# Two transformer layers with cross attention: context features split 128 and 64 with the second passes on the two row halves of the array, an earlier identity, and one copy moved to ScalarE

### Which function is being tuned?

```python
x = x + L0_xattn(layernorm(x), ctx)   # x: 2048 x 256, ctx: 1601 x 192, 16 heads of 64
x = x + L0_ffn(layernorm(x))          # 256 -> 1024, relu squared, 256, five spike steps
x = x + L1_xattn(layernorm(x), ctx)   # 16 heads of 16, then relu(out @ W1 + b1) @ W2 + b2
x = x + L1_ffn(layernorm(x))          # quantised gated network, 256 -> 768 -> 256

# L0_xattn: keys and values of the first 1597 rows of ctx, and a second, small
# attention over its last 4 rows with weights of its own
q = x @ Wq + lora(x)
k, v = ctx[:1597] @ Wk + lora(ctx[:1597]), ctx[:1597] @ Wv + lora(ctx[:1597])
out = softmax(q k^T / 8) v + softmax(q (ctx[1597:] @ Wk_ipa)^T / 8) (ctx[1597:] @ Wv_ipa)
out = out @ Wo + bo + lora(out)
# L1_xattn: the same context, biases, no lora: k = ctx @ Wk + bk, v = ctx @ Wv + bv
```

### What does the change do?

The context's features lie as 128 and 64 instead of 96 and 96. The 64 features are held twice, on partitions 0 to 63 and 64 to 127: of the weights by a second load, of the context by two VectorE copies ahead of the transposes. First passes use all 128 rows. Second passes use 64, by turns the lower and the upper half of the rows, and are issued together behind the first passes of their group (four units). The small attention's weights have zeros in the second copy, set by GpSimd. GpSimd builds the identities before it clears two other tiles. In the second attention ScalarE copies the block's result, not VectorE.

```diff
@@ tiles and loads
-        ctxT = sb("ctxT", [CH, 2, KCH * P])
+        ctxT = sb("ctxT", [P, 2, KCH * P])
-        wk, wv = sb("wk", [CH, 2, ID]), sb("wv", [CH, 2, ID])
-        wkc, wvc = sb("wkc", [CH, 2, D]), sb("wvc", [CH, 2, D])
+        wk, wv = sb("wk", [P, 2, ID]), sb("wv", [P, 2, ID])
+        wkc, wvc = sb("wkc", [P, 2, D]), sb("wvc", [P, 2, D])
+        REST = CD - P
+
+        def context_rows(tile, src, twice=True):
+
+            parts = [(tile[:, 0, :], src[0:P, :])]
+            for half in range(2 if twice else 1):
+                parts.append((tile[REST * half:REST * (half + 1), 1, :], src[P:CD, :]))
+            return parts
+
+        def half_of(k):
+            return slice(REST * (k % 2), REST * (k % 2) + REST)
+
...
@@ gpsimd
-            nc.gpsimd.memset(mem.ipaU[:], 0.0).then_inc(padded, 1)
-            nc.gpsimd.memset(downT[:], 0.0).then_inc(padded, 1)
             nc.gpsimd.memset(mem.ident[:], 0.0).then_inc(padded, 1)
             nc.gpsimd.memset(mem.identb[:], 0.0).then_inc(padded, 1)
-            pool.wait_ge(padded, 4)
+            pool.wait_ge(padded, 2)
             for ident in (mem.ident, mem.identb):
                 nc.gpsimd.affine_select(out=ident[:], in_=ident[:], compare_op=ALU.not_equal, fill=1.0, base=0,
                                         pattern=[[-1, P]], channel_multiplier=1).then_inc(consts, 1)
             nc.gpsimd.memset(mem.ones[:], 1.0).then_inc(consts, 1)
+            nc.gpsimd.memset(mem.ipaU[:], 0.0).then_inc(padded, 1)
+            nc.gpsimd.memset(downT[:], 0.0).then_inc(padded, 1)
...
+            pool.wait_ge(proj_out, U_KC)
+            nc.gpsimd.memset(wk[REST:P, 1, :], 0.0).then_inc(zeros_set, 1)
+            pool.wait_ge(zeros_set, 1)
+            pool.wait_ge(proj_out, U_VC)
+            nc.gpsimd.memset(wv[REST:P, 1, :], 0.0).then_inc(zeros_set, 1)
@@ vector, prologue
+            dve.wait_ge(ctx_in, 32)
+            for tiles, n in ((slice(0, KCH - 1), P), (slice(KCH - 1, KCH), rows_of(KCH - 1, CTX))):
+                nc.vector.tensor_copy(ctx_sb[0:n, tiles, CD:2 * P], ctx_sb[0:n, tiles, P:CD]).then_inc(up_and_context, 1)
@@ tensor, prologue
             pe.wait_ge(consts, 4)
-            pe.wait_ge(ctx_in, 32)
+            pe.wait_ge(up_and_context, 3)
...
+            def key_pieces(u0, weights, total):
+
+                for nb in range(KPIECES):
+                    at, w = key_piece(nb, total)
+                    free_bank(u0 + nb)
+                    nc.tensor.matmul(ps[:, (u0 + nb) % 8, 0:w], weights[:, 0, :], ctxT[:, 0, at:at + w], start=True, stop=False)
+                for nb in range(KPIECES):
+                    at, w = key_piece(nb, total)
+                    nc.tensor.matmul(ps[:, (u0 + nb) % 8, 0:w], weights[half_of(nb), 1, :], ctxT[half_of(nb), 1, at:at + w],
+                                     start=False, stop=True).then_inc(proj, 1)
+
             for p in range(PAIRS):
-                for nb in range(KPIECES):
-                    at, w = key_piece(nb, ORG)
-                    u = U_K + KPIECES * p + nb
+                key_pieces(U_K + KPIECES * p, wk[:, :, p * P:(p + 1) * P], ORG)
+            pe.wait_ge(l1_in, 16 * 8)
+            for c in range(DCH):
+                key_pieces(U_KC + KPIECES * c, wkc[:, :, c * P:(c + 1) * P], CTX)
+            for c0 in range(0, KCH, 2):
+                units = [(c, half) for c in range(c0, min(c0 + 2, KCH)) for half in range(2)]
+                for c, half in units:
+                    n, u = rows_of(c, CTX), U_V + 2 * c + half
                     free_bank(u)
-                    for i in range(2):
-                        last = nc.tensor.matmul(ps[:, u % 8, 0:w], wk[:, i, p * P:(p + 1) * P], ctxT[:, i, at:at + w],
-                                                start=(i == 0), stop=(i == 1))
-                    last.then_inc(proj, 1)
...
+                    nc.tensor.matmul(ps[0:n, u % 8, :], ctxT[:, 0, c * P:c * P + n], wv[:, 0, half * BLK:(half + 1) * BLK],
+                                     start=True, stop=False)
+                for c, half in units:
+                    n, u = rows_of(c, CTX), U_V + 2 * c + half
+                    nc.tensor.matmul(ps[0:n, u % 8, :], ctxT[half_of(half), 1, c * P:c * P + n],
+                                     wv[half_of(half), 1, half * BLK:(half + 1) * BLK], start=False, stop=True).then_inc(proj, 1)
...
+            def values1(chunks):
+
+                for c, u in chunks:
+                    n = rows_of(c, CTX)
+                    free_bank(u)
+                    nc.tensor.matmul(ps[0:n, bank_of(u), 0:D], ctxT[:, 0, c * P:c * P + n], wvc[:, 0, :], start=True, stop=False)
+                for c, u in chunks:
+                    n = rows_of(c, CTX)
+                    nc.tensor.matmul(ps[0:n, bank_of(u), 0:D], ctxT[half_of(c), 1, c * P:c * P + n], wvc[half_of(c), 1, :],
+                                     start=False, stop=True).then_inc(proj, 1)
@@ attention, vector (second attention only: own_sum is False there)
-                if not own_sum:
-
-                    dve.wait_ge(values_done, n * KCH + 2 * KCH)
-                    dve.wait_ge(attn_done, n + 2)
-                    nc.vector.tensor_copy(outs[:], ps[:, O_BANK, :]).then_inc(out_copied, 1)
@@ attention, scalar, at the end of a block
+                act.wait_ge(values_done, n * KCH + 2 * KCH)
                 if own_sum:
-                    act.wait_ge(values_done, n * KCH + 2 * KCH)
                     nc.scalar.copy(attn[:, bass.ds(n * BLK, BLK)], ps[:, O_BANK, :]).then_inc(out_copied, 1)
+                else:
+
+                    act.wait_ge(attn_done, n + 2)
+                    nc.scalar.copy(outs[:], ps[:, O_BANK, :]).then_inc(out_copied, 1)
```

More of the change, by code:

```diff
@@ L33 @@
 CTX, CD = 1601, 192
-CH = CD // 2
 IPA = 4
@@ L102, in prologue @@
         flat = mem.attn0[:].rearrange("p g n -> p (g n)")
-        ctx_sb = flat[:, TOK:TOK + KCH * CD].rearrange("p (t d) -> p t d", d=CD)
-        ctxT = sb("ctxT", [CH, 2, KCH * P])
+        ctx_sb = flat[:, TOK:TOK + KCH * 2 * P].rearrange("p (t d) -> p t d", d=2 * P)
+        ctxT = sb("ctxT", [P, 2, KCH * P])
         xn = flat[:, 6 * TOK:8 * TOK].rearrange("p (t d) -> p t d", d=D)
@@ L107, in prologue @@
         wq = sb("wq", [P, DCH, ID])
-        wk, wv = sb("wk", [CH, 2, ID]), sb("wv", [CH, 2, ID])
-        wkc, wvc = sb("wkc", [CH, 2, D]), sb("wvc", [CH, 2, D])
+        wk, wv = sb("wk", [P, 2, ID]), sb("wv", [P, 2, ID])
+        wkc, wvc = sb("wkc", [P, 2, D]), sb("wvc", [P, 2, D])
         bkc, bvc = sb("bkc", [P, DCH]), sb("bvc", [P, D])
         dq, do = sb("dq", [P, DCH, RANK]), sb("do", [P, PAIRS, RANK])
-        dk, dv = sb("dk", [CH, 2, RANK]), sb("dv", [CH, 2, RANK])
-        DQ, DK, DV, DO = 0, D, D + CD, D + 2 * CD
+        dk, dv = sb("dk", [P, 2, RANK]), sb("dv", [P, 2, RANK])
+        DQ, DK, DV, DO = 0, D, 2 * D, 3 * D
         downT = flat[:, 3 * TOK:3 * TOK + DO + ID]
@@ L133, in prologue @@
         x_in, ctx_in, lora_in, w_in, wo_in = (sem(n) for n in ("x_in", "ctx_in", "lora_in", "w_in", "wo_in"))
-        consts, padded, up_zeroed = sem("consts"), sem("padded"), sem("up_zeroed")
+        consts, padded, up_and_context = sem("consts"), sem("padded"), sem("up_and_context")
         kv_in, l1_in, bo_in = sem("kv_in"), sem("l1_in"), sem("bo_in")
@@ L145, in prologue @@
         ipa_exp, ipa_probs, ipa_turned, ipaT_ready = sem("ipa_exp"), sem("ipa_probs"), sem("ipa_turned"), sem("ipaT_ready")
-        ipa_u, u_ready, ipa_in, pi_zeroed, k_padded = (sem(n) for n in ("ipa_u", "u_ready", "ipa_in", "pi_zeroed", "k_padded"))
+        ipa_u, u_ready, ipa_in, zeros_set, k_padded = (sem(n) for n in ("ipa_u", "u_ready", "ipa_in", "zeros_set", "k_padded"))
         CT_UNITS = 2 * -(-KCH // 4)
@@ L180, in _ @@
             full = KCH - 1
-            sp.dma_start(ctx_sb[:, 0:full, :], I["ctx_768"][0, 0:full * P, :].rearrange("(t p) d -> p t d", p=P)).then_inc(ctx_in, 16)
-            sp.dma_start(ctx_sb[0:CTX - full * P, full, :], I["ctx_768"][0, full * P:CTX, :]).then_inc(ctx_in, 16)
-            sp.wait_ge(up_zeroed, 1)
+            sp.dma_start(ctx_sb[:, 0:full, 0:CD], I["ctx_768"][0, 0:full * P, :].rearrange("(t p) d -> p t d", p=P)).then_inc(ctx_in, 16)
+            sp.dma_start(ctx_sb[0:CTX - full * P, full, 0:CD], I["ctx_768"][0, full * P:CTX, :]).then_inc(ctx_in, 16)
+            sp.wait_ge(up_and_context, 1)
             for name, at in (("q", UQ), ("k", UK), ("v", UV), ("o", UO)):
@@ L188, in _ @@
             for tile, name in ((wk, "Wk"), (wv, "Wv")):
-                sp.dma_start(tile[:], I[f"L0_xattn_{name}"].rearrange("(c p) n -> p c n", p=CH)).then_inc(kv_in, 16)
+                for to, of in context_rows(tile, I[f"L0_xattn_{name}"]):
+                    sp.dma_start(to, of).then_inc(kv_in, 16)
             sp.dma_start(wq[:], I["L0_xattn_Wq"].rearrange("(c p) n -> p c n", p=P)).then_inc(w_in, 16)
@@ L196, in _ @@
```

(70 more changed lines are left out.)

### Where does the old version spend its time?

One profiled execution on the slowest core, in us unless ns is written; L12 is line 12 of the kernel. 1 busy time (PEld: TensorE's weight loads), 2 busy tenths in 40 slices (PEclk: granted clock), 3 DMA queues, 4 the chain that ended last, 5 costly groups with the idle time before them and its releaser, 6 DMA issues. The chain is left out here.

```text
span 2388.3 us, 50931 instructions
## 1 busy us (share of the span) xinstructions
PE 2195.6 (92%) x18996; PEld 1150.5 (48%) x18996; DVE 1729.4 (72%) x3192; ACT 1141.7 (48%) x1305; POOL 652.2 (27%) x353
## 2 busy tenths in 40 slices
PE   7999799999999999999989983999999999999927
PEld 4455344444444444455557651444444444446416
DVE  5635677777777777777734675898988989644494
ACT  1213255545554555555531220577777777822591
POOL 0000355555555555555531212000000000050000
PEclk9999799999999999999999995799999999999968
DMA  6430501111111111110010004500211200010001
GB/s 180 165 119 10 129 11 34 48 33 48 34 48 32 49 34 48 34 47 10 10 49 1 14 14 85 85 12 11 54 26 35 44 7 11 12 45 0 0 0 36
DMA packets 102141, 99.36 MB, mean 42 GB/s; under 512 B 45437, under 2 KB 78563, under 8 KB 101957
## 3 DMA queue, kind: packets, MB, share of 16 engines
q1 hardware_dynamic: 89958, 84.07, 13.9%
q10 hardware_dynamic: 11998, 12.51, 2.4%
HBM read 59.34 MB, written 24.62 MB: 35 GB/s over the span
## 5 line engine op out<-in xcount | busy, mean ns | idle before, releaser
L1055 DVE TENSOR_REDUCE a_peaks<-ps 128x1 f32<-128x400 f32 (+1 forms) x2048 | 1053.5, 568 | 216.3 <-PE ps L935 199.4
L1127 ACT ACTIVATE a_probs<-ps 128x1024 f32<-128x1024 f32 x800 | 795.4, 1022 | 553.2 <-PE ps L974 495.2
L935 PE MATMUL ps<-a_kst,a_qst 96*32 96x401 bf16 (+1 forms) x6144 | 726.0, 347 | 45.6 <-POOL a_outs L852 17.6
L974 PE MATMUL ps<-a_qst,a_kst 97*32 97x512 bf16 (+2 forms) x6336 | 760.5, 382 | 6.8 <-ACT a_probs L1127 2.0
L987 PE MATMUL ps<-a_probs,a_vst 128*64 128x512 f32 (+2 forms) x3328 | 666.7, 593 | 0.6 <-ACT a_probs L1127 0.6
L935 PEld LDWEIGHTS ps<-a_kst,a_qst 96*32 96x32 bf16 (+1 forms) x6144 | 266.1, 101 | 448.0 <-DVE a_peaks L1055 259.0
L974 PEld LDWEIGHTS ps<-a_qst,a_kst 97*32 97x32 bf16 (+2 forms) x6336 | 307.7, 104 | 250.7 <-issue 80.2
L794 POOL TENSOR_TENSOR a_sums<-a_sums,a_probs 128x1024 f32<-128x1024 f32 x128 | 315.5, 2465 | 240.8 <-ACT a_probs L1127 240.8
L987 PEld LDWEIGHTS ps<-a_probs,a_vst 128*64 128x64 f32 (+2 forms) x3328 | 193.0, 123 | 84.4 <-issue 37.2
L837 POOL TENSOR_TENSOR attn<-a_outs,a_recip 128x512 f32 (+1 forms) x16 | 20.5, 1279 | 614.8 <-DMA a_recip<-rows 614.8
L794 DVE TENSOR_TENSOR a_sums<-a_sums,a_probs 128x1024 f32<-128x1024 f32 x128 | 159.7, 1248 | 31.7 <-ACT a_probs L1127 31.7
(11 more groups left out here) (245 smaller groups left out, 1907.7 us busy)
## 6 DMA issues: line engine op xcount, KB each, us to landing
a_qst<-qs_attn SPq DMA_DIRECT2D x44, 256.0 KB
a_recip<-rows SPq DMA_DIRECT2D x64, 128.0 KB, 2.9
a_vst<-values SPq DMA_DIRECT2D x40, 192.0 KB
a_kst<-keys SPq DMA_DIRECT2D x36, 200.0 KB
keys<-ks SPq DMA_DIRECT2D x8, 800.0 KB, 3.4
values<-vs SPq DMA_DIRECT2D x12, 512.0 KB, 2.6
a_qst<-queries SPq DMA_DIRECT2D x18, 256.0 KB
a_recip<-rows SPq DMA_DIRECT2D x64, 64.0 KB, 2.0
```

The source lines that it names most:

```text
L935: ins = nc.tensor.matmul(ps[m0:m0 + narrow, bank, 0:PIECE], qst[0:p1_rows, par, j, 0, query:query + narrow], kst[0:p1_rows, par, j, 0, at: ...
L974: ins = nc.tensor.matmul(ps[m0:m1, S_BANKS + 2 * (st % 2) + q, :], kst[0:rows, par, j, stack, c * P + m0:c * P + m1], qst[0:rows, par, j, ...
L1055: nc.vector.tensor_reduce(peaks[:, j * TPB + t, quarter:quarter + 1], ps[:, bank, 0:PIECE], AX.X, ALU.max).then_inc(look_reduced, 1)
L1127: nc.scalar.activation(probs[0:k, st % ring], ps[0:k, S_BANKS + 2 * (st % 2):S_BANKS + 2 * (st % 2) + 2, :], ACT.Exp, scale=scale).then_in ...
```

### How long did it take before?

| | |
|---|---|
| median of 3 runs | 2395.6 us (2392.69 to 2395.85) |
| profiled execution | 2390.07 us, span 2388.3 us |
| TensorE busy | 2195.6 us, 92% |
| VectorE busy | 1729.4 us, 72% |
| ScalarE busy | 1141.7 us, 48% |
| mean granted TensorE clock | 0.959 |
| prologue | 0 to about 214 us |
| second attention | about 1480 to 2116 us, 16 blocks |

### What did the forecast say?

TensorE was taken to set the pace of the prologue's key and value projections. The sum 2395.6 - 11 - 8 - 2 + 1 - 4 = 2371.6 became 2373 us with the split's switching cost, range 2363 to 2388.

### Did it help?

Faster: a run takes 0.58% less time than it did.

| | before | after |
|---|---|---|
| median | 2394.2 us (2392.69 to 2395.85, 4 runs) | 2380.2 us (2377.74 to 2381.54, 4 runs) |
| ratio | | 0.9942, 95% interval 0.9926 to 0.9957 |
| profiled execution | 2390.07 us, span 2388.3 us | 2379.4 us, span 2377.6 us |

The kernel became 14 us faster (10.3 to 17.7 by the interval); 22.6 were forecast, 2373 us in a range of 2363 to 2388.

A forecast was written before the change was run, and what follows sets the result against it.

The forecast's parts named there:

- column groups of the array: Prologue values: eight float32 records of 512 columns took 1.12 us together, not 8 x 0.47; row halves assumed alike.
- the price of changing the array's row split: Whole kernel: cost of switching the array's split, allowed by giving 2373 us instead of the summed 2371.6.
- the 11 forecast from three record times a unit instead of four: First attention's keys: side-by-side 64-feature passes save one record a unit, 32 units x 0.35 = 11 us.
- the second attention's keys and the first eight value units give nothing: Prologue: no gain there, as VectorE sets the keys' end and early values wait behind its key, norm and store chain.
- The values' term: First attention's values in the prologue: 18 units x 0.47 = 8 us gained.
- The forecast's 0.47 us a record: Prologue values: the last 18 units took 33.54 us for 72 records, 0.47 us each.
- The forecast that the stores allow this: Prologue values: a pair of chunks (four units) leaves every 4.0 us against 5.6 us on TensorE.
- The second attention's values: Prologue: 13 narrow units give about 2 us.
- The start: Kernel start: GpSimd's gap moves with its select or 1.8 us of clearing follows it; 0 to 2 us lost, 1 counted.
- The moved copy: Second attention's block ends: a 0.69 us copy leaves VectorE, TensorE's waits for maxima are 5.0 us; 4 us gained.

### Why the direction and the range were right and the gain was smaller than forecast

**Main cause of the gain: two 64-feature passes work side by side on the two halves of the array's rows.** In the changed kernel the eight second-pass records of four key units take 1.54 us instead of 8 x 0.336 = 2.69. With all second passes put on the same half, and nothing else changed, they take 2.88 us and the kernel 2396.2 us, 0.16% above the kernel before (interval 0.01 to 0.3% above) instead of 0.58% below. The forecast had seen such overlap only for column groups of the array and assumed it for row halves, which no row showed; the assumption held. The page "TensorEngine Tiling (Array Packing)" of the Trainium skill, section Theoretical Speedup, gives up to 2x for a contraction of at most 64 rows. Without the 0.2 us told of next, the stretch takes 1.34 us, half of 2.69: the trace agrees.

**The step that was mis-sized is the price of changing the array's row split: 1.4 us allowed for the whole kernel, about 6 measured.** A change between 128-row and 64-row passes costs 0.2 us, and there are two in each group of four units. On the first attention's keys that made 7.6 us (42.96 to 35.32 us) of the 11 forecast from three record times a unit instead of four: in each group 0.4 us of the 1.34 that could be saved went to the changes, 3.1 us in all. About 2 us more went the same way in the first attention's values and 1 in the second's. That it is the change shows in three orders of the same work: eight key units took 8.47, 8.83 and 9.63 us with two, four and eight changes. It is there without any overlap as well: with all second passes on one half, each stretch of eight records took 2.88 us instead of 2.69. The page "TensorEngine Tiling (Array Packing)" of the Trainium skill, section Key Properties, says that changing the tiling mode drains the engine; the runs agree that a change costs, and put 0.2 us to it. Of the 7.3 us that TensorE was ahead at the end of the keys, the next stage got 6.3, since the last four units are completed together in the last 1.5 us of a group, and VectorE finishes its own work on them 2.3 us behind TensorE (73.6 against 71.2 us), where it had been 1.3 us behind (79.8 against 78.5).

**That the second attention's keys and the first eight value units give nothing was right.** From the end of the keys to VectorE's first copy of values 29.0 us passed before (78.53 to 107.56) and 30.1 after (71.23 to 101.28); VectorE's chain (keys, normalisation, first copies) and the store of the keys, for which ScalarE waits over 10 us in both traces, set that time.

**The values' term: 8 us forecast, 5.7 measured.** The stage from the first copy to the next transposes went from 35.1 to 29.4 us, 5.7 gained, and a steady group of four units takes 5.55 us instead of 16 records x 0.43 = 6.9, again 0.4 us short of the full saving. The forecast's 0.47 us a record was a mean over a stretch whose first 4.0 us ran at a granted clock of 0.50; at the full clock a record takes 0.43. The forecast that the stores allow this was right: in the steady groups VectorE waits for TensorE (2.30 us before a copy). Only behind the last group a store shows: VectorE waits 1.52 us for it, and TensorE 1.84 us instead of 0.84 before the next transposes. The second attention's values were forecast at 2 us for 13 chunks; the nine early ones gave 0.7 us (7.88 to 7.23): their records are half as wide, and a change costs the same. TensorE's time on the last four fell by 0.2 us a pair (1.89 to 1.66), among waits.

**A difference that is not the change's: 1.4 us at a lower clock.** The small attention's value products, the same 32 records, took 4.97 us at a granted clock of 0.71 before and 6.35 us at 0.54 after. But with the prologue of before and only the copy moved they took 6.82 us at 0.50, and in five other profiled kernels with the 128 and 64 layout 5.35 to 6.69 us at 0.65 to 0.51. So the clock there differs from run to run with either prologue, and no run shows a loss by the change. In all of them these products come behind 3.5 us or more of other very narrow matmuls. The full clock is 2.4 GHz, and a mean near one half is a stretch spent mostly at 1.2 GHz.

**The start: 0 to 2 us lost were forecast, 0.3 measured in the profiled run of the change.** The keys begin at 35.91 instead of 35.57 us; over the profiled runs of six kernels with the new start they begin at 35.79 to 36.93, of two with the old one at 35.21 and 35.57, so the loss is 0.2 to 1.7 us. GpSimd's gap before its first select mostly moved with it (9.24 to 9.79 us, select 1.1 us earlier), but the 1.8 us of clearing now lie between it and the constant that TensorE also waits for, so the first transpose started 0.66 us later.

**The moved copy: 4 us forecast, no gain shown by any time, 2.3 to 5.4 us in the traces of its stage.** With the copy put back on VectorE and the rest of the change kept, the kernel took 2379.3 us, 0.9941 of the kernel before (0.992 to 0.9962) against 0.9942; with the copy alone moved, 2391.3 against 2391.9 (ratio 0.9995, 0.9981 to 1.0008). Both intervals leave room for no gain as well as for 4 us. In the traces the blocks are shorter: 14 of the 16 blocks of the second attention (all but the first and the last) took 520.1 us before and 520.0 with the copy put back, and 514.7 to 517.7 in the five profiled kernels that have it on ScalarE and the rest of that stage as before (517.7 in the changed kernel, 516.1 with the copy alone moved), 3.8 us less on average. So nothing contradicts the size of this term, and nothing but the traces supports it.

What the forecast lacked is what VectorE does with the time it gets back. Between 1480 and 2110 us TensorE's waits for VectorE's maxima under the looks (the score matmuls made only to find them) fell from 5.8 to 2.0 us, and nine blocks of 14 became 0.4 to 0.5 us shorter; the waits for ScalarE's exponentials rose only from 2.0 to 3.1 us. But VectorE, freed of 0.69 us, reached its inversion of the row sums before these had landed: five waits inside the blocks, 4.8 us together, against one of 0.9 before (three to five waits in the five kernels). Moving the inversion four looks later removed them, and all 14 blocks took 36.7 to 36.8 us, 514.5 together.

Together the terms of the forecast made 24 us ahead of its own allowance, and the profiled executions differ by 10.7 us: about 12.6 at the start of the queries, 1.4 given back to the clock in these two runs, 1.3 more gained in the second attention, the rest differences of under 1 us in stages that the change doesn't touch. The 3 us between this and the 14 us of the medians lie within the spread from run to run.

### What carries over to other kernels?

Contractions of at most 64 rows can be paired on the two row halves of the array, with data in both halves; here the results went to different banks, and the second cost no time (no run puts both into one bank). Passes of one kind should then be gathered in long stretches, as each change of the split costs 0.2 us here. Letting every second group run in reverse order halves the changes without more work: the first attention's keys took 33.9 us instead of 35.3, though the kernel's 2378.0 us is not told from 2380.2. When work is taken off an engine that isn't the bottleneck, look at what it does next: an in-order wait that used to be met in time may now come too early, and has to be moved back by as much as the engine got ahead.

### What did the runs show of the hardware?

- Two float32 matmuls of 64 rows on different halves of the rows, writing different PSUM banks, overlap fully: eight records of 401 columns in 1.34 us once the 0.2 us for the change of split is taken off, against 2.69 us one after the other.
- Going from 128-row to 64-row matmuls, or back, costs about 0.2 us each way, with or without overlap: eight key units took 8.47, 8.83 and 9.63 us with two, four and eight changes.
- Whether 64, 96 or 128 partitions are contracted makes no difference to the time of a float32 record: eight of 401 columns took 2.88 us with 128 rows and with 64 rows on one half, the change of 0.2 us included, and 2.69 with 96 rows.
- The granted clock of one short stretch differs from run to run of the same work: 32 narrow records took 4.97 us at 0.71 in one profiled run and 6.82 us at 0.50 in another with the same prologue.
